# Token-major x and B by VectorE blocks and a DRAM round trip instead of TensorE transposes

### What is the reference?

```python
h = _layernorm(x) * (1 + ca) + sa
zxbcdt = h @ W_in                         # 256 -> 512 z, 768 xBC, 8 dt
xBC = silu(causal_dwconv(xBC, conv_w, conv_b))    # x 512, B 128, C 128
dt = softplus(dt + dt_bias); A = -exp(A_log)
# SSD over chunks: 8 heads of 64, state of 128
scores = einsum('bcihn,bcjhn->bcijh', Cc, Bc) * Lmat
y_diag = einsum('bcijh,bcjhp->bcihp', scores, xt)
states = einsum('bcjhn,bcjh,bcjhp->bchpn', Bc, decay_states, xt)
y_off  = einsum('bcihn,bcih,bchpn->bcihp', Cc, exp(dA_cs), prev_states)
y = (y_diag + y_off + x * D) * silu(z)
x = x + ga * (rmsnorm(y) * norm_w) @ W_out
h = _layernorm(x) * (1 + cb) + sb
x = x + gb * sum_e weights[:, e] * (h @ expert_w[e] + expert_b[e])
```

### Which lines change?

The five turned blocks of a tile are made in four steps: VectorE turns 32x32 squares inside each 128x128 block of `feat` into `xbT`; four DMAs write them, in runs of 32 words (128 bytes), to the place in a DRAM buffer at which the block is fully turned; one DMA reads the buffer into `xb`; x and B are then used from `xb`. The TensorE transposes and the two ScalarE copies go. `ydiag_` makes 16 products with 32 columns of x each instead of 8 with 64. The rings `x2` and `h2_hi`/`h2_lo` lose a buffer each, and all engines have another order of steps (several hundred lines, left out).

```diff
-    NX2 = 9
-    NH2 = 3
+    NX2 = 8
+    NH2 = 2
+    XB = 5
+    xb_dram = nc.dram_tensor("xb_rows", [2, P, XB, P], F32, kind="Internal").ap()
-        bt = sb("bt", [P, 2, P])
-        xt = sb("xt", [P, DI])
+        xbT = sb("xbT", [P, XB, P])
+        xb = sb("xb", [P, 2, XB, P])
...
+            def put_xb(sp, x):
+                sp.wait_ge(S["xbT"], x.n + 1)
+                if x.n >= 2:
+                    sp.wait_ge(s_xb[x.j], 16 * x.pair)
+                rows = xb_dram[x.j].rearrange("(c i) f (q j) -> q i f c j", i=32, j=32)
+                for q in range(4):
+                    src = xbT[32 * q:32 * (q + 1)].rearrange("p f (c j) -> p f c j", j=32)
+                    with nc.allow_non_contiguous_dma(reason="blocks of 32 words"):
+                        sp.dma_start(rows[q], src).then_inc(s_put, 16)
+
+            def get_xb(sp, x):
+                sp.wait_ge(s_put, 64 * (x.n + 1))
+                if x.n >= 2:
+                    sp.wait_ge(S["xs"], x.n - 1)
+                    sp.wait_ge(S["ydiag"], x.n - 1)
+                    sp.wait_ge(S["state"], x.n - 1)
+                sp.dma_start(xb[:, x.j], xb_dram[x.j]).then_inc(s_xb[x.j], 16)
...
-            def bt_(act, x):
...
-                act.activation(bt[:, x.j], py[:, 0, P:2 * P], ACT.Copy).then_inc(S["bt"], 1)
...
-            def xt_(act, x):
...
-                act.activation(xt[:], px[:, 0], ACT.Copy).then_inc(S["xt"], 1)
...
+            def xbT_(dve, x):
+                dve.wait_ge(S["silu"], 3 * (x.g + 1))
+                if x.n >= 1:
+                    dve.wait_ge(s_put, 64 * x.n)
+                dve.transpose(xbT[:], feat[:, x.q, 0:XB, x.tok]).then_inc(S["xbT"], 1)
...
-                mm_(py[:, 0, 0:P], feat[:, x.q, XT, x.tok], feat[:, x.q, XT + 1, x.tok], True, True)
-                pe.transpose(py[:, 0, P:2 * P], feat[:, x.q, XT, x.tok], ident[:]).then_inc(S["G"], 1)
-
-            def xT_(pe, x):
+                mm_(py[:, 0, 0:P], feat[:, x.q, XT, x.tok], feat[:, x.q, XT + 1, x.tok], True, True).then_inc(S["G"], 1)
...
                 for h in range(NH):
-                    half = slice(h % 2 * HD, (h % 2 + 1) * HD)
-                    last = mm_(py[half, 0, h // 2 * P:(h // 2 + 1) * P], xt[:, h * HD:(h + 1) * HD], lm[:, x.j, h], True, True)
+                    for c in range(0, HD, 32):
+                        part = slice(h % 2 * HD + c, h % 2 * HD + c + 32)
+                        last = mm_(py[part, 0, h // 2 * P:(h // 2 + 1) * P], x_of_tokens(x)[:, h * HD + c:h * HD + c + 32], lm[:, x.j, h], True, True)
...
-                mm_(px[:, 0], bt[:, x.j], xs[:], True, True).then_inc(S["state"], 1)
+                mm_(px[:, 0], xb[:, x.j, XT], xs[:], True, True).then_inc(S["state"], 1)
```

More of the change, by code:

```diff
@@ L250, in squares, with x_of_tokens @@
             return y4[:, 1] if j else ysq[:]
+        def x_of_tokens(x):
+            return xb[:, x.j, 0:XT].rearrange("p f n -> p (f n)")
         def state_before(x):
@@ L355, in _ @@
+            do(get_xb, sp, 2)
             do(load_E, sp, 3)
-            do(load_xres, sp, 3)
-            do(load_xres, sp, 2)
             do(put_cs, sp, 4)
             do(load_L, sp, 4)
+            do(get_xb, sp, 3)
             do(load_L, sp, 5)
+            do(put_xb, sp, 4)
             do(load_E, sp, 4)
+            do(load_xres, sp, 2)
+            do(get_xb, sp, 4)
+            do(load_xres, sp, 3)
+            do(put_xb, sp, 5)
+            do(load_xin, sp, 12)
+            do(get_xb, sp, 5)
@@ L372, in _ @@
+            do(get_xb, sp, 7)
             do(load_L, sp, 8)
             do(load_L, sp, 9)
+            do(load_xres, sp, 6)
             do(load_xres, sp, 7)
             do(load_E, sp, 8)
+            do(put_xb, sp, 8)
+            do(get_xb, sp, 8)
             do(load_E, sp, 9)
+            do(put_xb, sp, 9)
+            do(store, sp, 0)
+            do(load_xin, sp, 16)
             do(load_L, sp, 10)
-            do(load_xin, sp, 16)
             do(load_xres, sp, 8)
-            for n in range(16, NTILE + 0, T):
+            do(put_xb, sp, 10)
@@ new lines, in _ @@
+            do(get_xb, sp, 9)
+            do(get_xb, sp, 10)
+            do(store, sp, 1)
+            do(load_E, sp, 10)
+            do(load_L, sp, 11)
+            do(put_cs, sp, 12)
+            do(load_xres, sp, 9)
+            for n in range(20, NTILE + 0, T):
+                do(load_E, sp, n - 9)
+                do(put_xb, sp, n - 9)
+                do(load_E, sp, n - 8)
+                do(get_xb, sp, n - 9)
+                do(load_L, sp, n - 8)
+                do(store, sp, n - 18)
+                do(put_xb, sp, n - 8)
+                do(load_L, sp, n - 7)
+                do(store, sp, n - 17)
+                do(load_xres, sp, n - 10)
+                do(get_xb, sp, n - 8)
+                do(put_xb, sp, n - 7)
+                do(load_xres, sp, n - 9)
+                do(load_E, sp, n - 7)
+                do(load_L, sp, n - 6)
+                do(load_xres, sp, n - 8)
+                do(load_xin, sp, n)
+                do(get_xb, sp, n - 7)
+                do(put_xb, sp, n - 6)
+                do(load_xres, sp, n - 7)
+                do(store, sp, n - 16)
+                do(store, sp, n - 15)
+                do(get_xb, sp, n - 6)
@@ L395, in _ @@
[L395 to L399, removed]
+                do(put_cs, sp, n - 4)
+            do(load_E, sp, NTILE - 9)
+            do(put_xb, sp, NTILE - 9)
+            do(load_E, sp, NTILE - 8)
+            do(get_xb, sp, NTILE - 9)
+            do(load_L, sp, NTILE - 8)
+            do(store, sp, NTILE - 18)
+            do(put_xb, sp, NTILE - 8)
@@ L401, in _ @@
+            do(load_L, sp, NTILE - 7)
+            do(store, sp, NTILE - 17)
+            do(load_xres, sp, NTILE - 10)
+            do(get_xb, sp, NTILE - 8)
+            do(put_xb, sp, NTILE - 7)
+            do(load_xres, sp, NTILE - 9)
+            do(load_E, sp, NTILE - 7)
+            do(load_L, sp, NTILE - 6)
+            do(load_xres, sp, NTILE - 8)
+            do(get_xb, sp, NTILE - 7)
+            do(put_xb, sp, NTILE - 6)
+            do(load_xres, sp, NTILE - 7)
             do(store, sp, NTILE - 16)
+            do(store, sp, NTILE - 15)
@@ L412, in _ @@
-            do(load_L, sp, NTILE - 4)
-            do(store, sp, NTILE - 13)
+            do(put_xb, sp, NTILE - 5)
+            do(load_E, sp, NTILE - 4)
+            do(get_xb, sp, NTILE - 5)
+            do(load_L, sp, NTILE - 4)
+            do(store, sp, NTILE - 14)
+            do(put_xb, sp, NTILE - 4)
+            do(load_L, sp, NTILE - 3)
+            do(store, sp, NTILE - 13)
+            do(load_xres, sp, NTILE - 6)
+            do(get_xb, sp, NTILE - 4)
+            do(put_xb, sp, NTILE - 3)
@@ L636, in _ @@
-            do(scd_, pool, 5)
[L637 to L642, removed]
+            do(y2_, pool, 4)
+            do(xs_, pool, 4)
+            do(rs_, pool, 2)
+            do(xd_, pool, 5)
+            do(x2r_, pool, 2)
+            do(x2r_, pool, 3)
+            do(n_lo, pool, 10)
+            do(h2lo_, pool, 0)
+            do(xs_, pool, 5)
+            do(ve2_, pool, 2)
@@ L655, in _ @@
[L655 to L664, removed]
+            do(xd_, pool, 7)
+            do(h2lo_, pool, 2)
+            do(exs_, pool, 0)
+            do(halo, pool, 12)
+            do(exb_, pool, 0)
+            do(eall_, pool, 0)
+            do(x2r_, pool, 4)
@@ L665, in _ @@
+            do(x2r_, pool, 5)
+            do(xs_, pool, 7)
+            do(y2_, pool, 7)
+            do(exs_, pool, 1)
+            do(og_, pool, 0)
+            do(ve2_, pool, 4)
+            do(out_, pool, 0)
+            do(rstd2_, pool, 4)
+            do(xd_, pool, 8)
+            do(scd_, pool, 7)
+            do(exb_, pool, 1)
             do(n_lo, pool, 12)
-            do(out_, pool, 0)
-            do(exb_, pool, 1)
+            do(h2lo_, pool, 4)
+            do(eall_, pool, 1)
+            do(y2_, pool, 8)
@@ L708, in _ @@
[L708 to L713, removed]
-            for n in range(20, NTILE + 0, T):
+            for n in range(20, NTILE + 0, T):
+                do(n_ve, pool, n - 4)
+                do(og_, pool, n - 18)
+                do(rs_, pool, n - 12)
+                do(y2_, pool, n - 10)
+                do(scd_, pool, n - 10)
+                do(out_, pool, n - 18)
+                do(n_rstd, pool, n - 4)
+                do(xd_, pool, n - 9)
+                do(eall_, pool, n - 17)
+                do(x2r_, pool, n - 12)
+                do(h2lo_, pool, n - 14)
+                do(og_, pool, n - 17)
+                do(exs_, pool, n - 16)
+                do(exb_, pool, n - 16)
+                do(out_, pool, n - 17)
+                do(x2r_, pool, n - 11)
+                do(eall_, pool, n - 16)
+                do(og_, pool, n - 16)
+                do(y2_, pool, n - 9)
+                do(exs_, pool, n - 15)
+                do(out_, pool, n - 16)
+                do(ve2_, pool, n - 12)
@@ new lines, in _ @@
```

(390 more changed lines are left out.)

1711 lines of the change are left out of this document (678 added, 1033 removed).

### Where does the old version spend its time?

The page is one execution under the profiler, slowest core; times in us unless marked ns, Lnnn a source line. Parts: engine busy times, 40 slices in busy tenths (PEclk is TensorE's granted clock), DMA queues, the critical chain, the costliest instruction groups (busy, mean ns, idle before and its releaser), DMA issues. The chain is left out here.

```text
span 2100.7 us, 49785 instructions
## 1 busy us (share of the span) xinstructions
PE 2055.6 (98%) x15714; PEld 1759.5 (84%) x15714; DVE 1751.8 (83%) x3813; ACT 1797.6 (86%) x4276; POOL 1632.8 (78%) x1753
## 2 busy tenths in 40 slices
PE   6899999999999999999999999999999999999998
PEld 5678888888888888888888888888888888888885
DVE  6888888888888888888888888888888888888873
ACT  5788898888988888988889988889988889988883
POOL 3567887778887788887778887788877778877787
PEclk9899999999999999999999999999999999999999
DMA  4222222221222221221222222222222222222210
GB/s 159 77 82 60 86 84 67 72 92 59 87 79 65 80 92 59 87 75 59 89 81 69 87 67 64 92 78 73 87 67 64 92 72 79 87 67 65 82 54 24
DMA packets 152197, 160.94 MB, mean 77 GB/s; under 512 B 15129, under 2 KB 134529, under 8 KB 151937
## 3 DMA queue, kind: packets, MB, share of 16 engines
q1 hardware_dynamic: 150160, 157.63, 24.0%
q10 hardware_dynamic: 1776, 0.12, 0.1%
HBM read 139.88 MB, written 17.83 MB: 75 GB/s over the span
## 5 line engine op out<-in xcount | busy, mean ns | idle before, releaser
L1615 DVE SCALAR_TENSOR_TENSOR feat<-pa,cw,feat 128x512 f32<-128x512 f32 x567 | 424.1, 748 | 59.9 <-ACT feat L967 49.6
L2471 PE MATMUL pe<-e_hi,h_hi 128*128 128x512 f32 x1024 | 457.9, 447 | 3.2 <-ACT ex L1113 1.9
L2471 PE MATMUL pe<-e_hi,h_lo 128*128 128x512 f32 x1024 | 402.2, 393 | 0.0
L2471 PE MATMUL pe<-e_lo,h_hi 128*128 128x512 f32 x1024 | 400.0, 391 | 0.0
L2471 PE MATMUL pa<-h_hi,w_hi 128*128 128x260 f32 x1260 | 370.5, 294 | 2.9 <-DVE feat L1615 2.6
L1030 ACT ACTIVATE lm<-lm,e3in 128x128 f32<-128x128 f32 x1024 | 322.3, 390 | 47.3 <-DMA lm<-cs_rows 47.2
L2471 PE MATMUL pa<-h_lo,w_hi 128*128 128x260 f32 x1260 | 355.5, 282 | 0.0
L2471 PE MATMUL pa<-h_hi,w_lo 128*128 128x260 f32 x1260 | 354.7, 281 | 0.0
L1040 ACT ACTIVATE lm<-lm,lndt 128x128 f32<-128x128 f32 x1024 | 325.8, 393 | 0.8
L561 POOL TENSOR_TENSOR ex<-ex 128x512 f32<-128x512 f32 x128 | 165.1, 1289 | 169.2 <-ACT ex L1113 169.1
L1797 DVE SCALAR_TENSOR_TENSOR eacc<-pe,wg,eacc 128x256 f32<-128x256 f32 x512 | 244.3, 477 | 33.4 <-PE pe L2471 19.0
(11 more groups left out here) (187 smaller groups left out, 5436.9 us busy)
## 6 DMA issues: line engine op xcount, KB each, us to landing
lm<-cs_rows SPq DMA_DIRECT2D x128, 512.0 KB, 4.4
ebc<-cs_rows SPq DMA_DIRECT2D x256, 128.0 KB, 3.7
xin<-_attn_hidden_states_dram SPq DMA_DIRECT2D x32, 512.0 KB, 4.1
xres<-_attn_hidden_states_dram SPq DMA_DIRECT2D x128, 128.0 KB, 3.3
out_dram<-x SPq DMA_DIRECT2D x128, 128.0 KB, 3.1
gz<-in_L_wmod_dram SPq DMA_DIRECT2D x2, 512.0 KB, 8.9
ex<-in_L_ffn_expert_w_dram SPq DMA_DIRECT2D x1, 1024.0 KB, 10.2
x<-in_L_ffn_expert_w_dram SPq DMA_DIRECT2D x1, 1024.0 KB, 12.3
```

Of the source, the lines that this page charges most:

```text
L1615: dve.scalar_tensor_tensor(out=acc, in0=proj_bank(x, i)[:, :, 1 + j:1 + j + HT], scalar=cw[:, f, j:j + 1], in1=acc, op0=ALU.mult, op1=ALU. ...
L2471: return pe.matmul(o, lhsT=l, rhs=r, start=start, stop=stop, skip_group_check=True)
```

### How fast was the old version?

| what | value |
| --- | --- |
| median of 3 executions | 2103.02 us (2099.47 to 2104.77) |
| the profiled execution | 2102.47 us, its span 2100.7 us |
| TensorE matmul busy | 2055.6 us, 98% |
| VectorE, ScalarE, GpSimd busy | 1751.8, 1797.6, 1632.8 us |
| TensorE's idle time before all its steps, longest entry | 6.7 us |
| copy `xt`, 128 times, mean | 592 ns |
| copy `bt`, 128 times, mean | 272 ns |
| VectorE convolution tap, 128x512, mean | 748 ns |
| load of `lm` for a tile, 512 KB, issue to landing | 4.4 us |
| small-packet queue q10 | 1776 packets, 0.12 MB, 0.1% of 16 engines' span |

### Faster or slower?

The edit cost 0.89% of the run time.

The changed kernel takes 2122.2 us (median of 4, 2116.99 to 2125.57) against 2103.89 us for the kernel before in the same comparison. The ratio is 1.0089, with a 95% interval from 1.0062 to 1.0116: the change makes the kernel 0.9% slower.

What follows compares the result with a forecast made beforehand. The prediction took TensorE, busy 98% of the span, to bound the kernel: 2103 - 60 (transposes) - 8 (xT excursion) + about 10 (new waits) gave 2045 us, with a range from 2010 to 2110 us.

Steps and rivals of the forecast that it cites:

- TensorE bounds the kernel, so what leaves its queue shortens the time nearly one for one: TensorE, busy 98% of the span: five transposes a tile removed, 0.47 us a tile, 60 us over 128 tiles.
- a later first tile: Start of the run: one of the items, with busier VectorE and fewer buffers, behind about 10 us of new waits.
- The 8 us for one excursion less: TensorE's queue: the xT step, an excursion between other products, goes; 5 to 10 us back, 8 in the sum.
- Splitting the within-chunk products gains nothing: TensorE: sixteen 64-column instructions last 1.09 us, thirty-two with 32 columns about 0.96 us; splitting by itself gains nothing.
- VectorE's squares take 96 us and have room: VectorE: 640 elements a tile, about 0.75 us, 96 us in all; about 1850 us of work, 91% of the span.
- ScalarE loses 110 us: ScalarE's work falls by 0.86 us a tile, 110 us.
- The DMA engines are 50 to 85% busy and set no pace: DMA engines, 50 to 85% busy in a tile's 16 us: no bound, but loads of lm land later.
- the two prices used: DMA writes, 2560 packets a tile: 3 us of 16 engines at 19 ns a packet, 8.6 us at 54 ns.
- About 10 us for new waits: Added to the sum for a busier VectorE, one x2 and one h2 buffer less, and a later first tile.
- The strongest way to the other side: Small writes at 100 ns each make DMA engines set the pace, 21 us a tile, near 2300 us; slower: 0.14.

### Why was the prediction wrong?

Forecast were 2045 us in a range from 2010 to 2110 us; measured were 2122 us. The main cause of the slower kernel is the round trip through DRAM, as a serial chain with writes of 128-byte runs. It costs 39 us over the same kernel with nothing turned (2122 against 2083 us); with the same bytes in runs of 2560 bytes and all waits kept, 32 of them come back (2090 us). The gain that should have covered this was small: 68 us were forecast, and with nothing turned the changed kernel is 20 us faster than the kernel before. So of the 77 us between forecast and result, 48 are gain that did not come and 29 are cost above the 10 us set aside for it.

**TensorE bounds the kernel, so what leaves its queue shortens the time nearly one for one.** This step failed first, and by the larger amount. That TensorE was 98% busy was right, and so nearly was the size of what left: in the old order, leaving out transposes and copies took 53.2 us off its busy time, 60 were forecast. But the time fell only from 2102 to 2096 us. The other 47 us came back as idle time of TensorE, much of it ahead of products that need ScalarE or VectorE. The page showed them at 86 and 83% as if they had room. Meanwhile ScalarE's wait for the load of the decay matrix grew from 47 to 84 us; which chain held the old order is not shown. In the changed kernel's order, with nothing turned, the step held in mid-run: a group of four tiles took 61.75 us against 63.31, 0.39 us a tile where 0.47 were forecast, which would be 50 us over the run. But TensorE stood idle 27 us longer than before in the first 200 us and after 1800 us. The forecast had no separate term for this: it named a later first tile among several items worth 10 us together. What in the new order makes the start and the end longer no run shows. The 8 us for one excursion less can't be seen either: TensorE's busy time fell by 56 us.

**Splitting the within-chunk products gains nothing.** Right: 1.01 us in place of 1.02 from start to start.

**VectorE's squares take 96 us and have room.** Right where it counted. They took 107.4 us, 839 ns each, and with them alone added to the new order the kernel took 2081 us, against 2083 without.

**ScalarE loses 110 us.** It lost 135, but not for the reason given. Leaving out the two copies in the old order took 81 us off its busy time. The rest came with the new order, which the forecast did not price: ScalarE loads its activation tables 131 times in place of 189, 168.1 us in place of 242.5.

**The DMA engines are 50 to 85% busy and set no pace.** The load came out lower, at 43% of the span. All added transfers, writes and reads, took 3.2 us a tile of the 16 engines, where 4 to 9.6 had been forecast. That is 18 ns a packet, the lower of the two prices used (19 and 54 ns). Long packets lower the queue's share from 42.8% of 2123.8 us to 37.8% of 2088.5 us, over 16 engines and 128 tiles about 0.9 us a tile, or 6 ns for each packet saved. The page "DMA: Bandwidth & Descriptors" of the Trainium skill, section "Why small descriptors are slow (HBM only)", states a fixed overhead of about 3 cycles for each packet. The trace agrees in direction: fewer packets, less time for the same bytes. But load was the wrong question.

**About 10 us for new waits.** This term was mis-sized: the round trip's waits alone were 39 us. It counted a busier VectorE, which cost nothing (2081 against 2083 us), and two smaller buffer rings and a later first tile, which no run parts from the new order. It left out that squares, four writes and a read follow one another behind a single squares buffer. From the last of a group's convolved channels to the first use of x by tokens this took 10.3 us (median of 31 groups), where before, by TensorE transposes and a 592 ns copy, it took 2.5. The new order leaves 8.5 us for it, which is what the same stretch takes with nothing turned. The rest delays a group, and in mid-run a group takes 1.5 us longer. Cutting only the chain's link to the squares, with all work kept, gave 2099 us; making its writes' runs long gave 2090 us. The term also left out the queue itself: issuing a 128-byte-run write takes a median of 639 ns against 422 ns for a long one, four a tile, ahead of other transfers in the same queue.

**The strongest way to the other side** was to be DMA engines so full of small writes, at 100 ns each, that they set the pace, near 2300 us. The 100 ns came from no row, and 21 us a tile would be 2688 us over 128 tiles. The direction was the measured one and the mechanism was another: latency and queue order, at 43% load.

**The new order** was suspected during the study and cleared as the cause of the slowdown. With nothing turned in either, it took 2083 us where the old one took 2096, in spite of its longer start and end.

Left open is how the 32 us of the small runs divide between the longer issue in the queue and the later landing (3.3 against 2.2 us); no run parted them. Nor was the full round trip run in the old order.

### What carries over to other kernels?

Before pricing what leaves the busiest engine, leave it out in a run and look at the time: here 53 us of work were worth 6 in the old order, and 56 us were worth 20 in the new one. Compare the start and the end apart from mid-run, as a gain for each tile can be lost there. Price a detour through DRAM as a chain, from its first instruction to the use of the result, set against the room that the order of steps leaves for it, with the issues that stand behind it in the same queue, and not by the load on the DMA engines. If a layout has to be mended on the way, mending it in 128-byte runs can cost more than the rest of the detour.

### What did the runs show of the hardware?

The cost of issuing a transfer grew with its number of runs: 80 KB in 640 runs of 128 bytes took the queue a median of 639 ns (up to 3358), and in 32 rows of 2560 bytes 422 ns (up to 2063). On the DMA engines themselves the difference was small: 120 us of the 16 engines' time for 311,296 packets, 6 ns a packet. VectorE turned 640 float32 elements per partition in 32x32 squares in 839 ns, 1.3 ns an element; its other float32 passes of 512 elements took 670 to 990 ns, 1.3 to 1.9 ns an element.
